# Shifting the token halves by one position in a two-FFN kernel with a decayed scan between

**Profile.** One profiled execution on the slowest core, in us unless ns is written; L12 is line 12 of the kernel. 1 busy time (PEld: TensorE's weight loads), 2 busy tenths in 40 slices (PEclk: granted clock), 3 DMA queues, 4 the chain that ended last, 5 costly groups with the idle time before them and its releaser, 6 DMA issues.

```text
span 125.3 us, 2365 instructions; the slowest of 8 cores (123.9 to 125.3 us)
## 1 busy us (share of the span) xinstructions
PE 116.8 (93%) x860; PEld 106.4 (85%) x860; DVE 85.5 (68%) x180; ACT 66.6 (53%) x124; POOL 44.5 (36%) x54
## 2 busy tenths in 40 slices
PE   5999999999999999998998996998899999999991
PEld 5889899999899999998987895675589888898990
DVE  0667899869786696658886999999377762440451
ACT  4466882596744864684675789805045323232320
POOL 4010000472516433444597367979000043033200
PEclk9999999999999999999999999999999999999999
DMA  3999997764688327992000000000000000000001
GB/s 90 198 256 265 318 326 191 186 173 160 165 285 240 103 59 203 260 347 98 5 0 0 0 0 5 3 0 3 0 0 0 5 0 0 0 0 0 5 0 42
DMA packets 4187, 12.50 MB, mean 100 GB/s; under 512 B 592, under 2 KB 1232, under 8 KB 4048
## 3 DMA queue, kind: packets, MB, share of 16 engines
q1 hardware_dynamic: 3888, 12.19, 33.8%
q10 hardware_dynamic: 288, 0.16, 0.4%
HBM read 12.22 MB, written 0.13 MB: 99 GB/s over the span
## 4 chain that ended last, share of the span: by engine, by line
PE 33%; issue 19%; DVE 15%; POOL 14%; DMA 8%; ACT 7%; SPq 1%; POOLq 0%; DVEq 0%
POOL sil L427 12%; DMA raw<-in_w 8%; PE G L1201 5%; PE U L1201 5%; PE Y L1136 4%; PE Y L1138 3%; PE Y L1137 3%; DVE w_lo L782 3%; PE G L1205 2%; PE U L1205 2%; DVE raw L1037 2%; PE T L1217 2%; ACT L506 2%; DVE turned_sb L833 2%; DVE stats L743 1%
## 5 line engine op out<-in xcount | busy, mean ns | idle before, releaser
L427 POOL TENSOR_TENSOR sil<-sil,cb 128x512 f32<-128x512 f32 (+1 forms) x11 | 16.6, 1517 | 37.2 <-ACT sil L561 22.2
L782 DVE TENSOR_TENSOR w_lo<-raw,w_hi 128x1024 fp32r<-128x1024 f32 (+2 forms) x21 | 22.9, 1102 | 0.9 <-ACT w_hi L553 0.8
L1136 PE MATMUL Y<-w_hi,turned_sb 128*128 128x256 f32 x75 | 21.9, 291 | 0.9 <-DVE w_lo L782 0.4
L1137 PE MATMUL Y<-w_hi,turned_sb 128*128 128x256 f32 x75 | 20.9, 279 | 0.0
L1138 PE MATMUL Y<-w_lo,turned_sb 128*128 128x256 f32 x75 | 20.9, 278 | 0.0
L553 ACT CAST w_hi<-raw 128x1024 fp32r<-128x1024 f32 (+2 forms) x20 | 19.1, 973 | 2.8 <-DMA raw<-in_w 2.8
L578 ACT CAST turned_sb<-T 128x512 fp32r<-128x512 f32 (+2 forms) x21 | 11.3, 539 | 10.5 <-PE T L1217 8.3
L1136 PEld LDWEIGHTS Y<-w_hi,turned_sb 128*128 128x128 f32 x75 | 14.1, 188 | 1.9 <-DVE turned_sb L833 1.0
L803 DVE TENSOR_TENSOR T<-sil,U 128x512 f32<-128x512 f32 (+1 forms) x14 | 8.9, 637 | 10.0 <-POOL sil L427 9.8
L427 POOL TENSOR_TENSOR sil<-sil,comb 128x512 f32<-128x512 f32 (+1 forms) x5 | 5.4, 1076 | 25.9 <-ACT sil L564 25.9
L561 ACT ACTIVATE sil<-G 128x512 f32<-128x512 f32 (+1 forms) x14 | 7.8, 555 | 12.7 <-PE G L1138 12.6
(11 more groups left out here) (203 smaller groups left out, 271.6 us busy)
## 6 DMA issues: line engine op xcount, KB each, us to landing
raw<-in_w SPq DMA_DIRECT2D x15, 512.0 KB, 5.1
aw<-in_aw SPq DMA_DIRECT2D x1, 1280.0 KB, 10.0
raw<-in_w SPq DMA_DIRECT2D x3, 384.0 KB, 7.1
raw<-in_w SPq DMA_DIRECT2D x3, 256.0 KB, 3.7
cst<-in_consts SPq DMA_DIRECT2D x1, 514.5 KB, 6.8
x<-in_x ACTq DMA_DIRECT2D x1, 128.0 KB, 3.4
x<-in_x SPq DMA_DIRECT2D x1, 128.0 KB, 3.2
power_t<-in_decay_rows SPq DMA_DIRECT2D x1, 128.0 KB, 6.7
```

What stands on the lines that cost most here:

```text
L427: nc.gpsimd.tensor_tensor(by, by, weight, ALU.mult).then_inc(scaled_done, 1)
L782: nc.vector.tensor_tensor(piece(w_lo, i), raw[:, i % RAW, 0:n], piece(w_hi, i).bitcast(F32), ALU.subtract).then_inc(lo_done, 1)
L1136: nc.tensor.matmul(out, m_h, w_h, start=first, stop=False)
L1137: nc.tensor.matmul(out, m_l, w_h, start=False, stop=False)
```

**Timings so far.**

| what | value |
|---|---|
| time, median of 3 runs (range) | 127.47 us (127.44 to 127.8) |
| the profiled execution's own time | 127.42 us |
| its span on the slowest core | 125.3 us |
| spans of the 8 cores | 123.9 to 125.3 us |
| TensorE busy | 116.8 us (93%) |
| VectorE busy | 85.5 us (68%) |
| ScalarE busy | 66.6 us (53%) |
| GpSimd busy | 44.5 us (36%) |
| granted TensorE clock | 1.000 on seven cores, 0.998 on one |

**Task.**

```python
x = x + 0.5 * ffn(layernorm(x))                    # mixture of experts, 16 experts + shared
x = x + attn(layernorm(x))
x = x + 0.5 * ffn(layernorm(x))

def attn(x):                                       # H = 16 heads of D = 16
    xx = concat([x[:, 1:2], x[:, :-1]]) - x        # token before (token 1 for token 0) minus this
    r, k, v = ((x + xx * tm_m) @ Wm.T for m in "rkv")
    g = sigmoid((x + xx * tm_g) @ Wg.T)
    w = exp(-exp(time_decay))
    for t in range(T):                             # per head; S is D x D
        kv = k[t][:, None] * v[t][None, :]
        o[t] = r[t] @ (S + time_first[:, None] * kv)
        S = w[:, None] * S + kv
    y = (o * g) @ Wo.T
    return layernorm(y) * ln_w + ln_b
```

**Change tried.** The two halves that a core works on are shifted by one token. The own half becomes the tokens from `first - 1` to `last - 1`, and the prefix half holds the first 127 tokens and the core's last token. The mix with the token before then needs the own half alone for 127 of the 128 tokens; the last own token comes from the prefix half and gets projections of one column (`last_token`). The residual for the output is put together in `x_own` by two DMA copies.

With this the order of work changes. The last four down steps of the first FFN are computed for OWN alone, and for PRE behind it (`late_downs`), with buffers for their inputs in `spread_sb`; the own half's norm comes ahead of the prefix's. The four spread matrices are made after this, one for two batches each, no longer within the FFN. The decay rows are made by ScalarE as exponentials (`decay_rows`) in place of GpSimd multiplications. The weight sums for the output norm move from VectorE to GpSimd and ScalarE. GpSimd's prefix additions come behind its first products of the scan. Four small loads come earlier.

Diff, cut to its core:

```diff
+LATE_DOWN = STEPS_1 - 4
+IT_SLOT = [s % TR for s in range(LATE_DOWN)] + [TR, 0, TR + 1, 1] + [s % TR for s in range(STEPS_1, STEPS)]
...
 # GpSimd
-            pool.wait_ge(decay_done, 1)
-            for k in range(K):
-                part = decay_t[:, k::K, :]
-                nc.gpsimd.tensor_scalar(part, part, decay[:, k:k + 1], None, ALU.mult).then_inc(dt_done, 1)
-            nc.gpsimd.memset(ks[:, :, 0:1], 0.0).then_inc(pads_set, 1)
+            nc.gpsimd.memset(ks[:, :, 0:1], 0.0).then_inc(pads_set, 1)
+            pool.wait_ge(prep_mean, K)
+            pool.wait_ge(inter_done, STEPS_1)
+            for k in range(K):
+                nc.gpsimd.tensor_scalar(wz[:, k, :], wo[:, k, :], prep_mv[:, k, 0:1], None,
+                                        ALU.subtract).then_inc(wz_step, 1)
+            pool.wait_ge(wz_step, K)
+            pool.wait_ge(c_loaded, 16)
+            nc.gpsimd.tensor_tensor(wz, wz, ln_w.unsqueeze(1).broadcast_to([P, K, C]), ALU.mult).then_inc(wz_step, 1)
+            pool.wait_ge(x_moved, 32)
+            nc.gpsimd.tensor_tensor(x_own, x_own, ln_b, ALU.add).then_inc(x_biased, 1)
...
-            pool.wait_ge(r_out, 1)
+            pool.wait_ge(r_out, 2)
             for b in range(BATCHES):
                 pool.wait_ge(scan_done, b + 1)
...
                 if b == 0:
-                    pool.wait_ge(g_scaled, K)
-                    nc.gpsimd.tensor_tensor(xm["g"], xm["g"], ha[:, :, P + 1:SEQ + 1], ALU.add).then_inc(xm_g_done, 1)
+                    add_prefix(0, "k")
                 if b == 1:
-                    pool.wait_ge(ru_done, K)
-                    nc.gpsimd.tensor_tensor(own, own, ks[:, :, 1:P + 1], ALU.mult).then_inc(ruk_done, 1)
+                    add_prefix(1, "v")
...
 # ScalarE
+            def decay_rows():
+                act.wait_ge(dt_set, 2)
+                act.wait_ge(lam_done, 2)
+                for k in range(K):
+                    part = decay_t[:, k::K, 1:]
+                    nc.scalar.activation(part, part, ACT.Exp, scale=lam_neg[:, k:k + 1]).then_inc(dt_done, 1)
...
             for s in range(6, STEPS_1):
                 silu(s)
                 it_high(s - 1)
                 for i in pieces_in(s):
                     piece_high(i)
-                if SPREAD_AT <= s < SPREAD_AT + 3:
-                    spread_matrices(s - SPREAD_AT)
-            load_table(1, ACT.Exp)
             it_high(STEPS_1 - 1)
-            decays()
             load_table(2, ACT.Sqrt)
             norm_root(N_A0)
-            norm_root(N_A1)
-            spread_matrices(3)
+            spread_matrices(0)
             wait_all_split(act)
             act.wait_ge(h_turned, 3)
-            nc.scalar.copy(ha[:, :, P + 1:SEQ + 1], by_k(half(T[0], 0))).then_inc(ha_done, 1)
-            act.wait_ge(h_turned, 4)
-            nc.scalar.copy(ha[:, :, 1:P + 1], by_k(half(T[1], 0))).then_inc(ha_pre, 1)
-            nc.scalar.copy(ha[:, :, 0:1], by_k(half(T[1], 0))[:, :, 1:2]).then_inc(ha_first, 1)
+            nc.scalar.copy(ha[:, :, P:SEQ], by_k(half(T[0], 0))).then_inc(ha_done, 1)
+            norm_root(N_A1)
+            load_table(1, ACT.Exp)
+            decays()
...
+            act.wait_ge(v_mm, 1)
+            nc.scalar.copy(v_hi[:, :, 1:P], by_k(half(U[0], 0))[:, :, 0:P - 1]).then_inc(v_hi_done, 1)
+            act.wait_ge(k_mm, 1)
+            nc.scalar.copy(ks[:, :, 1:P], by_k(half(U[1], 0))[:, :, 0:P - 1]).then_inc(k_out, 1)
+            act.wait_ge(h_turned, 4)
+            nc.scalar.copy(ha[:, :, 0::SEQ], by_k(half(T[1], 0))[:, :, 1::P - 2]).then_inc(ha_first, 1)
+            nc.scalar.copy(ha[:, :, 1:P], by_k(half(T[1], 0))[:, :, 0:P - 1]).then_inc(ha_pre, 1)
+            decay_rows()
+            act.wait_ge(r_mm, 1)
+            nc.scalar.copy(r_t[:, :, 0:P - 1], by_k(half(T[1], 0))[:, :, 0:P - 1]).then_inc(r_out, 1)
+            act.wait_ge(r_last_mm, 1)
+            nc.scalar.copy(r_t[:, :, P - 1:P], Y[1][:, 2 * C - K:].unsqueeze(2)).then_inc(r_out, 1)
+            act.wait_ge(v_lo_done, 1)
+            nc.scalar.copy(v_t[:, :, 0:P - 1], by_k(half(U[0], 0))[:, :, 0:P - 1]).then_inc(v_out, 1)
             act.wait_ge(xx_pre_done, 1)
             scale_prefix("k")
...
+            spread_matrices(1)
             scale_prefix("v")
...
-            load_table(6, ACT.Exp)
             token_powers()
...
 # VectorE
-            for t in (PRE, OWN):
-                add_ffn(t, STEPS_1 - 1, x[:, t, :])
-            dve.wait_ge(ffn_added, 2)
-            for t in (OWN, PRE):
-                norm_stats(N_A0 + t, x[:, t, :])
-            for t in (OWN, PRE):
+            def norm_tokens(t):
                 dve.wait_ge(cb_turned, 1)
                 norm_scale(N_A0 + t, x[:, t, :], h[:, t, :], ln_h)
+            add_ffn(OWN, STEPS_1 - 1, x[:, OWN, :])
+            dve.wait_ge(ffn_added, 1)
+            norm_stats(N_A0, x[:, OWN, :])
+            norm_tokens(OWN)
+            add_ffn(PRE, STEPS_1 - 1, x[:, PRE, :])
+            dve.wait_ge(ffn_added, 2)
+            norm_stats(N_A1, x[:, PRE, :])
...
+            norm_tokens(PRE)
+            prep_mean_of_rows()
...
             v_low()
-            prep_weights()
             dve.wait_ge(dt_done, K)
             dve.wait_ge(k_out, 1)
             outer(0)
...
 # TensorE
+            def late_downs():
+                for s in range(LATE_DOWN, STEPS_1):
+                    for n, tile in enumerate(PAIRS[s]):
+                        mm = down_half(s, n, tile, PRE, SEQ)
+                mm.then_inc(pre_down_done, 1)
...
-            for s in range(6, STEPS_1):
+            for s in range(6, STEPS_1 - 2):
                 gate_up(s, GATE)
                 gate_up(s, UP)
                 down(s - 2)
-            down(STEPS_1 - 2)
-            down(STEPS_1 - 1)
-            keep_clock(G[1], ident, WARM_NORM)
-            for t in (OWN, PRE):
-                turn_h(N_A0 + t, t, T[t], lambda bank, k: bank[:, k * P:(k + 1) * P])
+            for gu in (GATE, UP):
+                for s in (STEPS_1 - 2, STEPS_1 - 1):
+                    gate_up(s, gu)
+            for s in range(LATE_DOWN, STEPS_1):
+                down(s)
+            late_downs()
+            turn_h(N_A0, OWN, T[0], lambda bank, k: bank[:, k * P:(k + 1) * P])
             keep_clock(G[1], ident, WARM_MIX)
...
             own_values_project(U[0], v_mm)
             pe.wait_ge(xm_done, K)
             own_project("k", U[1], k_mm)
-            pe.wait_ge(spread_done, 4)
+            turn_h(N_A1, PRE, T[1], lambda bank, k: bank[:, k * P:(k + 1) * P])
             pe.wait_ge(v_hi_done, 1)
             pe.wait_ge(v_lo_done, 1)
             spread_v(0)
...
+            pe.wait_ge(ffn_added, 2)
+            last_token("r", Y[1], 2 * C - K).then_inc(r_last_mm, 1)
             for b in range(BATCHES):
                 if b + 2 < BATCHES:
                     spread_v(b + 2)
...
+                if b == 1:
+                    pe.wait_ge(xm_pre_done, 1)
+                    pe.wait_ge(v_out, 1)
+                    prefix_project("k", U[0], kpre_mm)
+                if b == 2:
                     pe.wait_ge(xm_pre_done, 2)
                     pe.wait_ge(k_out, 1)
                     prefix_project("v", U[1], vpre_mm)
                 if b == 3:
+                    pe.wait_ge(r_out, 2)
+                    gate_project(Y[1], g_mm)
+                if b == 4:
+                    prefix_state()
+                if b == 5:
                     own_sums()
...
 # host
-        own = x[second * P:(second + 1) * P]
-        prefix = x[:P] if second else np.concatenate([x[:P - 1], x[1:2]])
+        first, last = second * P, (second + 1) * P - 1
+        own = np.concatenate([x[first - 1:first] if second else x[1:2], x[first:last]])
+        prefix = np.concatenate([x[:P - 1], x[last:last + 1]])
```

More of the change, by code:

```diff
@@ L95 @@
 C_BEATS = C_BIAS + E
-C_ROUTE_END = C_BEATS + GROUPS * 2 * GROUPS
-C_HEAD = C_ROUTE_END
+C_PAR = C_BEATS + GROUPS * 2 * GROUPS
+PARAMS = ("time_decay", "time_first", "tm_v", "tm_k", "tm_r", "tm_g")
+C_AGE = C_PAR + K * len(PARAMS)
+LAST = ("v", "k", "r")
+C_LAST = C_PAR + K * PARAMS.index("tm_v")
+assert PARAMS[PARAMS.index("tm_v"):][:len(LAST)] == tuple("tm_" + m for m in LAST)
+C_EARLY_END = C_AGE + 1
+C_HEAD = C_EARLY_END
 C_MASK = C_HEAD + P
-C_PAR = C_MASK + P
-PARAMS = ("time_decay", "time_first", "tm_v", "tm_k", "tm_r", "tm_g")
-C_LNW = C_PAR + K * len(PARAMS)
+C_LNW = C_MASK + P
 C_LNB = C_LNW + C
@@ L204, in macaron, with it_part, slot_free @@
         turned_sb = sb("turned_sb", [P, 2, TR, WIDE], F32R)
-        it_hi, it_lo = turned_sb[:, 0], turned_sb[:, 1]
-        spread_sb = sb("spread_sb", [P, 3 * D // 4, P], F32R)
-        spread_parts = [spread_sb[:, i * D // 4:(i + 1) * D // 4] for i in range(3)]
+        spread_sb = sb("spread_sb", [P, 3 * D // 4 * P], F32R)
+        spread_parts = [spread_sb[:, g * D // 4 * P:(g + 1) * D // 4 * P].rearrange("p (j m) -> p j m", m=P) for g in range(3)]
```

(123 more changed lines are left out.)

178 lines of the change are left out of this document (79 added, 99 removed).

**After the run.** New time over old: 1.0468, so slower.

| what | before | after |
|---|---|---|
| time, median | 127.47 us | 133.52 us (132.96 to 133.93) |
| ratio to before, 95% interval | | 1.0468 (1.0436 to 1.05) |
| span of the slowest core | 125.3 us | 131.8 us |
| mean over the 8 cores: start of the own half's residual add (before, the second of two) | 63.81 us | 61.82 us |
| same: start of the first outer product | 71.20 us | 69.80 us |

What follows compares the result with a forecast made beforehand. A serial chain into a nearly gapless VectorE was taken to bound the stretch from first FFN to scan end: first outer product 2.9 us earlier, less 0.7 us in the scan, leaves about 2.2 us, so 125.2 us; range 124.0 to 126.6 us.

Steps and rivals of the forecast that it cites:

- The own half's add at about 61.5 us: End of first FFN: last four down steps for the own half alone, about 2.1 us of products moved behind its residual add.
- The 0.5 us of closed waits: First FFN: gate and up products of the last two steps come ahead of the downs, closing roughly 0.5 us of waits.
- First outer product at about 69 us, 2.9 us earlier: Start of the scan on VectorE: v copied at about 66.7 us, decay rows ready near 68.7 us, then the first outer product.
- the 1.1 us that left VectorE: Between v's low part and the first outer product: weight sums, some 1.1 us, go from VectorE to GpSimd and ScalarE.
- In the scan, 0.7 us off for a late spread matrix and later own sums: Scan: second spread matrix (0.6 us) late for batch 2 and own sums later, taking 0.7 us off the gain.
- The strongest way to slower: ScalarE's queue delays the outer product to 71 us, starves batches 2 to 6 by two more: 128.5 us; slower given 0.08.
- The lower clock: Rival in the scan: TensorE's lower clock causes the 6 us; holding it at 1.00 would return 3 us or more.
- That the prefix work now stands behind GpSimd's first products: Rival at the prefix state: GpSimd's chain makes it late; with the gate cut, standstill above 2.5 us, time above 132.5 us.
- That the added work itself costs the time, and not its order: Rival in the scan: more ScalarE instructions and one-column products are the cause; with three moves, time stays above 131 us.

**Why the prediction was wrong.**

**The main cause.** VectorE, which had one gap of 0.18 us in the scan before, stands still twice in the changed kernel: on the slowest core 3.44 us ahead of the third batch and 3.46 us ahead of the mask of the prefix state. The first comes from the last token's column of r. GpSimd computes its mix only after a wait of 4.4 us for two DMA copies of the residual, and ScalarE makes the second spread matrix only after r's last column, v's copy and a prefix scaling. With the addition that waits for the copies moved behind the third product, this standstill fell to between 1.6 and 2.05 us and the kernel to 131.63 us. The second comes from a gate projection that grew from 8 to 16 instructions, with 16 of one column behind it, which hold TensorE for 3.5 us ahead of the next spread and of the prefix state. With this projection cut to 8 instructions and nothing moved, it fell to 0.76 us and the kernel to 130.97 us. With the residual's bias added later, the spread matrix and the prefix state moved ahead, and the gate projection cut to its old 8 instructions, the kernel took 127.28 us instead of 133.52 us, a ratio of 1.001 to the kernel before. The cut leaves out half of the gate and the last token's k and v: it shows what this work costs, and is no way to save it.

**Point by point.**

- *The own half's add at about 61.5 us, by moving 2.1 us of down products behind it.* Right for the 2.1 us: those products stand behind it, and the add came at 61.8 us in the mean over the cores, 2.0 us earlier than the 63.8 us before. The 0.5 us of closed waits that the forecast added did not show: the last product of the first FFN began at 63.6 us in the mean, 63.5 us before. The forecast reckoned from 64.15 us on the slowest core, where the prefix half's add began; on the slowest core of the changed kernel the own half's add came at 62.9 us, 1.2 us earlier instead of 2.7 us, so the 61.5 us fits only the mean.
- *First outer product at about 69 us, 2.9 us earlier.* Half right: 69.8 us in the mean, 1.4 us earlier; 70.9 us on the slowest core, 1.0 us earlier. ScalarE's decay rows end last there, as forecast (1.40 us of idle time on VectorE ended by them). But from the own half's add to the outer product it took 8.0 us, against 7.4 us before: the 1.1 us that left VectorE were more than paid back on ScalarE. On the slowest cores it took 6.3 us from the add to the end of k's projection in both kernels, but from there to the outer product 1.62 us instead of 1.09 us, as ScalarE does k's copy, two copies of the prefix half and the two decay rows (0.91 us together) one after the other.
- *In the scan, 0.7 us off for a late spread matrix and later own sums.* This step failed, and it alone turned the sign: the stretch got longer by 6.8 us, not by 0.7 us. The late spread matrix was named, and it was indeed the last link of the first standstill, but it was priced by its own 0.6 us and not by its queue: what ScalarE waits for ahead of it (r's last column) and what GpSimd waits for ahead of that (the copies) were not followed. The gate projection's growth was not priced at all: the prediction said that the operations behind the first outer product stay the same in number and size. That holds for VectorE, not for TensorE, which feeds it.
- *The strongest way to slower: ScalarE's queue delays the outer product to 71 us and starves batches 2 to 6 by two more, 128.5 us.* It was near to what happened in kind: the outer product came at 70.9 us on the slowest core, and batch 2, the third, starved behind ScalarE. It was far in size, with 6.8 us in place of two, and it did not name TensorE's queue, which made the second standstill.

**Rivals.** The lower clock was there (0.79 of full speed between 74 and 82 us), but it came late in the first standstill, after TensorE had stood nearly still from 74.1 to 75.65 us, and the clock was at 1.00 again when the second began. With filler products that held it at 1.00 the kernel took 134.79 us and the second standstill was the same, 3.45 us. Those fillers lengthened the first standstill to 5.15 us, so they don't show the clock's price within it. An estimate from the changed kernel's timeline is 0.4 us: the four spread products that end this standstill took 1.2 us at the lower clock (75.65 to 76.83 us), four like them 0.8 us at full clock (81.57 to 82.39 us). That the prefix work now stands behind GpSimd's first products was a rival for the second standstill: with the gate projection cut and all else left, it fell to 0.76 us and the kernel to 130.97 us, so it is not the cause of more than that rest. That the added work itself costs the time, and not its order, is half right: the moves alone, with no work left out, brought the kernel to 129.91 us, and what lay between that and 127.28 us went only when the longer gate projection and the one-column products were cut.

**What stays open.** Behind the scan 0.6 us are lost; 0.35 us of it lies between the last scan's end and the gate product (1.86 us instead of 1.51 us on the slowest cores). With the moves and the cut together this stretch was 1.53 us again and 0.3 us were lost behind the scan; with either alone it stayed at about 1.85 us, and the cause stays open. How the second standstill divides between the longer gate and the last token's k and v was not tested either, as one edit cut both. With the full gate and the last token's columns kept, no kernel's median got under 129.9 us.

**What to carry to other kernels.**

When an engine works without a gap, price a change by what feeds it: for each wait in its loop, walk back through every in-order queue to the last thing that stands ahead, DMA included, and not only by the durations of the moved pieces. A special case of one token is not small by its data: its products hold TensorE as long as full ones, and a copy that nobody needs yet must not stand ahead of it in a queue. A single move that closes one standstill may only hand it to the next reader of the same queue, so look at what else stands behind the long piece before moving things around it.

**What the runs showed of the hardware.**

**A copy of 127 rows on one DMA engine.** The copy of 127 rows of 1 KB within SBUF was issued at 63.38 us, and GpSimd was released at 71.5 us, 8.1 us later, with a copy of one row issued at 65.52 us behind it. While it ran the DMA share was one sixteenth:

```profile
66.00:71.40 5.40, 5.17 (x40) 4.79 (x41) 3.87 (x11) 4.15 (x13) 1.09 (x1) 1.00 0.06 21
```

0.06 of 16 engines is the time of one engine, at 21 GB/s. The store of the 128 output rows, about as large, lands in 1.7 us, a load of 128 rows of x in 2.8 us; these two go to or come from HBM, so they differ from the copy in more than the number of rows. The Trainium skill, "DMA: Bandwidth & Descriptors", section "Why a DMA increments its semaphore by 16 and not by 1", says that the number of engines is the largest up to 16 that divides the outermost sizes, and that 127 partitions get one. By that rule, the share of 0.06 agrees. No run here copied 128 rows in its place.

**A product of one column costs as much as one of 128.** In the timeline of the changed kernel's slowest core the 16 one-column instructions of the last token's k and v hold TensorE from 84.02 to 85.73 us, 0.107 us each; the 16 instructions of 128 columns of the gate ahead of them take from 82.24 to 84.02 us, 0.111 us each. In both each instruction has its own load of 128 x 128 weights; the profile gives a single load 0.19 us, but loads overlap and start 0.11 us apart. The Trainium skill, "TensorE: Matmul & The Clock Gate", section "LDWEIGHTS (loading the stationary operand)", gives the load's time as its columns over 1.2 GHz; an estimate from that page for 128 columns is 107 ns. By it the loads would set the pace, and the 0.11 us from one load's start to the next agree. No run here left the loads out.

**A slower difference on VectorE.** The difference of the own half's neighbouring tokens, which the mix needs, took 1.18 us in the changed kernel against 0.43 us before, at nearly the same size (254 and 256 elements), while GpSimd ran a product of 512 columns from 66.03 to 67.12 us beside it. On all eight cores the difference began 0.20 us after this product and ended 0.28 us after its end. In the kernel before, a GpSimd product of 256 columns ran beside the difference too, but began 0.08 us behind it. So a GpSimd product beside it is not enough; whether one that began first is the reason was not tested. It hardly delayed the first outer product: TensorE was busy with v's products until it began k's, which wait for this difference, at 68.11 us.
